# Inputs in two packs, and three key units ahead of the values, in a cross-attention and mixture-of-experts kernel on eight cores

## The chip, the cores and the metric

The kernel runs on 8 cores of one Trainium2 chip. Every core runs the same program on its own data: core 4b + t computes the t-th block of 128 rows of batch b. No core waits for another. The metric is the device time of the slowest core, in microseconds.

## The reference, cut to what matters

```python
# x: (2, 512, 512), ctx: (2, 1024, 512); 16 query heads, 4 key/value heads of 128
def layer(x, ctx, pos_x, pos_ctx):
    xn = layernorm(x)
    q = rope(rms_norm(heads(xn @ Wq.T), q_norm_w), pos_x)
    kv = concat([ctx, xn], axis=1)                         # 1536 keys
    k = rope(rms_norm(heads(kv @ Wk.T), k_norm_w), concat([pos_ctx, pos_x]))
    v = heads(kv @ Wv.T)
    x = x + softmax(q @ k.T * SCALE) @ v @ Wo.T            # key/value heads shared by 4 query heads
    return x + ffn(layernorm(x))                           # 8 experts, top 2, and one shared expert
```

All products up to the router are wanted in nearly full float32 precision. The experts' products are in bfloat16.

## The kernel before, in words

**Tiling.** A core has 12 key tiles of 128 rows: 8 of the context and 4 of x, of which tile 3 (`OWN`) holds its own 128 rows. The first stage projects them into units: `("k", i)` and `("v", i)` for the 12 tiles and `("q", g)` for the four groups of query heads, each 12 matmuls of 128x128 by 128x512. Attention over four groups of heads follows, then the output projection, the router and the experts.

**High and low parts.** Each float32 operand of these products is split in two: ScalarE rounds it to a high part, and VectorE or GpSimd subtracts that from the original to get the low part. `high(i)` (L786) and `low(i)` (L1126) split the row tile i, `key_weights_low` (L1131), `value_weights_low` (L1137 on VectorE, L1017 on GpSimd) and `query_weights_low` (L1143, L1022) the weights, `value_low` (L1187) the values. A unit has high x high, high x low and low x high products (L467, L473, L476), and the first key unit has its own order (`first_keys`, L487 to L492).

**The path of a key unit.** TensorE projects (bank `PROJ.index % 4`); ScalarE squares it with sums (`squares`, L835); GpSimd makes the reciprocal root (`rms`, L1000 and L1002); ScalarE scales it (`normed`, L847); GpSimd makes the table of the tile (`key_tables`, L975, from cosines, sines and the norm weight) and the direct product (`direct`, L1011); VectorE makes the rotated product and adds (`rotate` L1169, `rope` L1178); TensorE turns it (`turn`, L504).

**Angles.** VectorE makes the angles of all tiles in three parts (`angles`, steps L1097 to L1109), ScalarE takes sines (L822), VectorE makes the cosines (`cosines`). `statistics(m)` (L1149) and `normalise_x(m)` (L1158) are the layer norm of the rows of x, with `rsqrt(m)` on GpSimd (L968, L970); TensorE then turns them (`turn_x`, L515).

**What sets the order.** Every engine has a list of steps written out by hand, and works it off strictly in order; semaphores tie the lists together. Loads up to the expert weights are all issued by SP (`load_c`, `load_wq` and plain calls) into one queue, in the order of the program, and SP too waits in order. Row tiles live in a ring `st` of three slots (`SLOT`, `BEFORE`): before, context tiles took slots 0 and 1 in turn, and slot 2 was kept for the own tile and the last one. `craw` is a ring of two raw context tiles, so `load_c(2)` has to wait for `low(0)`. TensorE runs some idle matmuls (L632) at the start and in two places near the end.

Attention (scores from L551) starts when the last projections are there, and from then on the loop over 48 steps, the output projection (L594, L626) and the experts (L713, L752) follow.

## Time and profile before

| | us |
|---|---|
| median of 3 runs | 276.09 |
| lowest and highest run | 275.58, 276.15 |
| the profiled execution | 276.94 |
| its span on the slowest core (core 3) | 274.8 |
| spans of the eight cores | 266.9 to 274.8 |

| engine, core 3 | busy us | share |
|---|---|---|
| TensorE matmul | 244.2 | 89% |
| VectorE | 205.5 | 75% |
| GpSimd | 164.0 | 60% |
| ScalarE | 150.1 | 55% |

The span is the time from the first to the last instruction on a core; some 2 us lie around it in the time of the execution. A busy share is an average over stages: from the start to about 114 to 121 us the projection stage runs, where four engines pass work to each other, and after it attention and the experts, where TensorE has nearly no gap. In a row of the timeline the two numbers in front are start and duration in us, and the bracket at the end is the idle time of the engine before it and what ended it.

### The profile page before, as it was taken

What the parts mean: (1) busy time and instruction counts of PE and PEld (TensorE: products, weight loads), DVE (VectorE), ACT (ScalarE), POOL (GpSimd) and SP (SyncE); (2) the same over time, 40 slices, a digit from 0 to 9 for tenths busy, and PEclk for the clock granted to TensorE, in tenths of its full rate; (3) what the DMA queues carried; (4) which work ended last, traced back from release to release, by engine and by line L of the source; (5) the groups of instructions that cost most, each with busy time, mean ns of one, the idle gap of its engine ahead of it and who ended that gap; (6) DMA issues with size and microseconds to landing.
All of it is one profiled execution on the core that took longest, in us unless ns stands there. A gap on an engine that the chain in (4) does not pass through costs nothing. (4 is left out here: it accounts for less than half of the span.)

```text
span 274.8 us, 3855 instructions; the slowest of 8 cores (266.9 to 274.8 us)
## 1 busy us (share of the span) xinstructions
PE 244.2 (89%) x1194; PEld 190.6 (69%) x1194; DVE 205.5 (75%) x322; ACT 150.1 (55%) x414; POOL 164.0 (60%) x167
## 2 busy tenths in 40 slices
PE   7599859977997699898999999975999988999995
PEld 4378658865885488786888678843887656678883
DVE  2479999966979967987685866489564999766652
ACT  4168673666777637546558563750537578322320
POOL 1068979918999939518767994795536946110000
PEclk9779979999999959999999999996899999999999
DMA  6998152023000000009998040069990899200001
GB/s 164 168 347 220 63 139 93 0 101 131 1 0 0 2 0 0 2 24 272 195 224 281 2 153 0 2 102 162 209 197 0 129 150 197 44 0 0 2 2 38
DMA packets 8451, 26.22 MB, mean 95 GB/s; under 512 B 1392, under 2 KB 2032, under 8 KB 6768
## 3 DMA queue, kind: packets, MB, share of 16 engines
q0 software_dynamic: 1152, 9.44, 20.5%
q1 hardware_dynamic: 7280, 16.54, 20.1%
q8 instruction: 10, 0.16, 0.2%
q14 instruction: 9, 0.07, 0.1%
HBM read 35.15 MB, written 0.26 MB: 129 GB/s over the span
## 5 line engine op out<-in xcount | busy, mean ns | idle before, releaser
L1068 POOL TENSOR_TENSOR work<-work_plain,work 128x512 fp32r<-128x512 f32 x48 | 65.6, 1373 | 32.9 <-ACT work L914 29.3
L1202 DVE TENSOR_REDUCE mx<-banks 128x1 f32<-128x512 f32 (+1 forms) x48 | 31.6, 685 | 22.3 <-PE banks L531 22.2
L911 ACT ACTIVATE work_plain<-banks 128x512 f32<-128x512 f32 x48 | 28.8, 600 | 29.3 <-PE banks L559 29.3
L467 PE MATMUL banks<-work 128*128 128x512 f32 x108 | 31.9, 418 | 1.7 <-ACT work L786 1.7
L476 PE MATMUL banks<-work 128*128 128x512 f32 x108 | 30.1, 400 | 1.0 <-DVE work L1126 1.0
L473 PE MATMUL banks<-work 128*128 128x512 f32 x108 | 30.3, 400 | 0.0
L914 ACT ACTIVATE work<-banks 128x512 fp32r<-128x512 f32 x48 | 28.8, 599 | 0.0
L1264 DVE TENSOR_TENSOR banks<-banks,work_plain 128x512 f32<-128x512 f32 x35 | 24.1, 689 | 1.9 <-ACT work_plain L911 1.7
L467 PEld LDWEIGHTS banks<-work 128*128 128x128 f32 x108 | 20.8, 202 | 6.4 <-issue 2.1
L476 PEld LDWEIGHTS banks<-work 128*128 128x128 f32 x108 | 20.8, 193 | 6.0 <-DVE work L1126 1.4
L1169 DVE TENSOR_TENSOR work_plain<-work_plain 128x256 f32<-128x256 f32 x32 | 22.6, 746 | 2.4 <-ACT work_plain L847 1.6
L473 PEld LDWEIGHTS banks<-work 128*128 128x128 f32 x108 | 20.8, 193 | 5.0 <-DVE work L1137 0.4
L1011 POOL TENSOR_TENSOR work_plain<-work_plain 128x512 f32<-128x512 f32 x16 | 22.4, 1404 | 2.9 <-ACT work_plain L847 2.6
L576 PE MATMUL banks<-work,kv 128*128 128x512 f32 x48 | 20.2, 421 | 3.6 <-POOL work L1068 3.4
L835 ACT ACTIVATE work_plain<-banks 128x128 f32<-128x128 f32 x64 | 17.0, 295 | 9.1 <-PE banks L476 7.7
L551 PE MATMUL banks<-q,kv 128*128 128x512 f32 x48 | 21.2, 442 | 0.0
L847 ACT ACTIVATE work_plain<-banks,rr 128x128 f32<-128x128 f32 x64 | 18.4, 380 | 4.5 <-POOL rr L1002 1.8
L786 ACT ACTIVATE kv<-banks 128x512 fp32r<-128x512 f32 x24 | 14.6, 619 | 10.9 <-PE banks L476 7.3
L573 PE MATMUL banks<-work,kv 128*128 128x512 f32 x48 | 19.5, 407 | 0.6 <-ACT work L914 0.6
L552 PE MATMUL banks<-q,kv 128*128 128x512 f32 x48 | 19.3, 402 | 0.0
L574 PE MATMUL banks<-work,kv 128*128 128x512 f32 x48 | 19.1, 398 | 0.0
L553 PE MATMUL banks<-q,kv 128*128 128x512 f32 x48 | 19.1, 397 | 0.0
(161 smaller groups left out, 551.0 us busy)
## 6 DMA issues: line engine op xcount, KB each, us to landing
kv<-in_wexp POOLq DMA_DIRECT2D x6, 1152.0 KB, 19.2
kv_plain<-in_wq SPq DMA_DIRECT2D x4, 1024.0 KB, 8.1
work_plain<-in_wo SPq DMA_DIRECT2D x4, 1024.0 KB, 10.8
work<-in_wexp POOLq DMA_DIRECT2D x2, 1152.0 KB, 23.3
q_plain<-in_ctxt SPq DMA_DIRECT2D x8, 256.0 KB, 4.2
work_plain<-in_sw SPq DMA_DIRECT2D x1, 1536.0 KB, 28.4
kv_plain<-in_wk SPq DMA_DIRECT2D x4, 256.0 KB, 4.9
kv_plain<-in_wv SPq DMA_DIRECT2D x4, 256.0 KB, 10.0
```

The lines of the kernel that those rows point to most:

```text
L467: pe.matmul(ps, high[:, c], weights[:, 0, c], start=(c == 0), stop=False)
L473: pe.matmul(ps, high[:, c], weights[:, 1, c], start=False, stop=False)
L476: mm = pe.matmul(ps, low[:, c], weights[:, 0, c], start=False, stop=(c == DC - 1))
L551: pe.matmul(ps_s[s % RING], kh[:, g, keys], q[:, g, 0], start=True, stop=False)
L576: pe.matmul(ps_o, vh[:, g, keys], pl[:, s % RING], start=False, stop=(kt == KT - 1)).then_inc(pv_mm, 1)
L911: act.activation(p[:, s % RING], ps_s[s % RING], ACT.Exp, scale=SCALE).then_inc(p_done, 1)
L914: act.activation(ph[:, s % RING], ps_s[s % RING], ACT.Exp, scale=SCALE).then_inc(ph_done, 1)
L1011: pool.tensor_tensor(per_head(kr[:, u % 2]), per_head(kn[:, u % 2]), table(kind, i)[:, 0:1, :].broadcast_to([P, REP, HD]), ALU.mult)\
L1068: pool.tensor_tensor(pl[:, s % RING], p[:, s % RING], ph[:, s % RING].bitcast(F32), ALU.subtract)\
L1169: dve.tensor_tensor(rot[:, :, a], src[:, :, b], table(kind, i)[:, 1:2, a].broadcast_to([P, REP, HALF]), ALU.mult)\
L1202: dve.tensor_reduce(mx[:, g % 2, heads[0]:heads[1], c:c + 1].rearrange("p h a -> p (h a)"), ps_m[max_bank(j)][:, 0:count * n].rearrange("p ...
L1264: dve.tensor_tensor(acc[:, g % 2] if last else ps_acc, p[:, (s - 1) % RING] if kt == 1 else ps_acc, p[:, s % RING], ALU.add).then_inc(acc_ ...
```

## The change

Four things are done together.

- The seven small constant inputs come as two: `early` (positions, inverse frequencies, the two norm weights; 332 float32 per partition) and `late` (identity, router weights, expert bias, the matrix for ties; 232 float32). The names `posi`, `invf`, `normw`, `idt`, `gatew`, `ebias` and `earlier` become views of them. The waits on the old semaphores become waits on `first_loaded` and `second_loaded`.
- SP issues `load_c(1)`, the first pack and `load_c(2)` ahead of the four wv loads; the second pack stands where the identity was.
- `first_keys` takes the products chunk by chunk of the weights as they come, instead of all high x high products first.
- The ring gives context tiles 0, 1 and 2 a slot each, so `high(2)` needn't wait for units of tile 0. TensorE projects k0, k1, k2, v0, v1, v2, k3 instead of k0, k1, v0, v1, k2, k3, v2, and the lists of ScalarE, VectorE and GpSimd change with it.

```diff
@@ -36,13 +37,13 @@
 C_TILES = tuple(i for i in range(KT) if i not in X_TILES)
 LAST = KT - 1
 
-SLOT = {i: (2 if i in (OWN, LAST) else i % 2 if i < OWN else (i - 1) % 2) for i in range(KT)}
+SLOT = {i: (i if i < OWN else 0 if i in (OWN, LAST) else 1 + i % 2) for i in range(KT)}
 
 BEFORE = {i: max((j for j in range(i) if SLOT[j] == SLOT[i]), default=None) for i in range(KT)}
 
 
 PROJ = [
-    ("k", 0), ("k", 1), ("v", 0), ("v", 1), ("k", 2), ("k", 3), ("v", 2), ("v", 3), ("q", 0), ("v", 4), ("k", 4),
+    ("k", 0), ("k", 1), ("k", 2), ("v", 0), ("v", 1), ("v", 2), ("k", 3), ("v", 3), ("q", 0), ("v", 4), ("k", 4),
     ("k", 5), ("v", 5), ("k", 6), ("k", 7), ("v", 6), ("q", 1), ("k", 8), ("v", 7), ("q", 2), ("v", 8), ("k", 9),
     ("q", 3), ("k", 10), ("k", 11), ("v", 9), ("v", 10), ("v", 11),
 ]
...
@@ -399,22 +402,17 @@
                 load_c(0)
                 for c in range(DC):
                     sp.dma_start(wraw[0][:, c], wk[:, c]).then_inc(wk_loaded[c], 16)
-                sp.dma_start(posi[:, :], pos).then_inc(const_loaded, 16)
-                sp.dma_start(invf[:, :], inv_freq).then_inc(const_loaded, 16)
                 load_c(1)
-                sp.dma_start(nw[:, :, 0, :], normw).then_inc(nw_loaded, 16)
+                sp.dma_start(first[:, :], early).then_inc(first_loaded, 16)
+                load_c(2)
                 for c in range(DC):
                     sp.dma_start(wraw[1][:, c], wv[:, c]).then_inc(wv_loaded[c], 16)
                 sp.dma_start(xres[:, :], x[:, 0]).then_inc(x_loaded[0], 16)
-                sp.dma_start(idt[:, :], ident).then_inc(idt_loaded, 16)
-                load_c(2)
+                sp.dma_start(second[:, :], late).then_inc(second_loaded, 16)
                 load_wq(0)
                 load_c(3)
                 sp.dma_start(xring[:, 1], x[:, 1]).then_inc(x_loaded[1], 16)
                 load_wq(1)
-                sp.dma_start(gatew[:, :, :], gate).then_inc(small_loaded, 16)
-                sp.dma_start(ebias[:, :], expert_bias).then_inc(small_loaded, 16)
-                sp.dma_start(earlier[:, :, :], before).then_inc(small_loaded, 16)
                 load_c(4)
 
                 sp.wait_ge(x_turned, 1)
...
@@ -482,20 +480,20 @@
                     ps, weights = bank("k", 0), wkv[:, 0]
                     high, low = st[:, SLOT[0], 0], st[:, SLOT[0], 1]
                     pe.wait_ge(st_high, 1)
+                    pe.wait_ge(st_low, 1)
                     for c in range(DC):
                         pe.wait_ge(w_high, c + 1)
                         pe.matmul(ps, high[:, c], weights[:, 0, c], start=(c == 0), stop=False)
-                    pe.wait_ge(st_low, 1)
-                    for c in range(DC):
                         pe.matmul(ps, low[:, c], weights[:, 0, c], start=False, stop=False)
+                        if c:
+                            pe.matmul(ps, high[:, c - 1], weights[:, 1, c - 1], start=False, stop=False)
                         pe.wait_ge(w_low, c + 1)
-                        mm = pe.matmul(ps, high[:, c], weights[:, 1, c], start=False, stop=(c == DC - 1))
-                    mm.then_inc(unit_mm, 1)
+                    pe.matmul(ps, high[:, DC - 1], weights[:, 1, DC - 1], start=False, stop=True).then_inc(unit_mm, 1)
 
                 def turn(kind, i):
                     u = UNIT[kind, i]
                     if u == 0:
-                        pe.wait_ge(idt_loaded, 16)
+                        pe.wait_ge(second_loaded, 16)
                     pe.wait_ge(rope_done, u + 1)
                     if u >= 2:
                         pe.wait_ge(k_low, u - 1)
...
@@ -638,8 +636,8 @@
                 first_keys()
 
                 for step, *what in (
-                    (project, "k", 1), (project, "v", 0), (project, "v", 1), (turn_x, 0), (project, "k", 2),
-                    (project, "k", 3), (project, "v", 2), (turn_x, 1), (turn, "k", 0), (turn, "k", 1),
+                    (project, "k", 1), (project, "k", 2), (project, "v", 0), (project, "v", 1), (turn_x, 0),
+                    (project, "v", 2), (project, "k", 3), (turn_x, 1), (turn, "k", 0), (turn, "k", 1),
                     (project, "v", 3), (project, "q", 0), (project, "v", 4), (project, "k", 4), (project, "k", 5),
                     (project, "v", 5), (project, "k", 6), (turn, "k", 2), (project, "k", 7), (turn, "k", 3),
                     (turn, "q", 0), (project, "v", 6), (project, "q", 1), (project, "k", 8), (turn, "k", 4),
...
@@ -872,12 +870,12 @@
 
                 for step, *what in (
                     (high, 0), (key_weights_high, 0), (key_weights_high, 1), (key_weights_high, 2),
-                    (key_weights_high, 3), (high, 1), (value_weights_high, 0), (value_weights_high, 1),
+                    (key_weights_high, 3), (high, 1), (high, 2), (value_weights_high, 0), (value_weights_high, 1),
                     (value_weights_high, 2), (value_weights_high, 3), (squares, "k", 0), (sines, 0),
-                    (squares, "k", 1), (normed, "k", 0), (high, 2), (query_weights_high, 0, 0), (normed, "k", 1),
-                    (query_weights_high, 0, 1), (value_high, 0), (high, 3), (value_high, 1), (high, 4),
-                    (query_weights_high, 0, 2), (squares, "k", 2), (query_weights_high, 0, 3), (squares, "k", 3),
-                    (normed, "k", 2), (sines, 1), (value_high, 2), (normed, "k", 3), (high, 5),
+                    (squares, "k", 1), (normed, "k", 0), (query_weights_high, 0, 0), (normed, "k", 1),
+                    (squares, "k", 2), (query_weights_high, 0, 1), (value_high, 0), (high, 3), (normed, "k", 2),
+                    (value_high, 1), (query_weights_high, 0, 2), (high, 4), (query_weights_high, 0, 3),
+                    (value_high, 2), (sines, 1), (squares, "k", 3), (high, 5), (normed, "k", 3),
                     (turned_high, "k", 0), (turned_high, "k", 1), (value_high, 3), (squares, "q", 0),
                     (query_weights_high, 1, 0), (query_weights_high, 1, 1), (value_high, 4), (normed, "q", 0),
                     (query_weights_high, 1, 2), (query_weights_high, 1, 3), (high, 6), (squares, "k", 4),
...
@@ -975,7 +973,7 @@
                         last = pool.tensor_tensor(
                             tabs[:, j, a].rearrange("p (a d) -> p a d", a=2),
                             src[:, i:i + 1, :].broadcast_to([P, 2, HALF]),
-                            nw[:, k, a].rearrange("p (a d) -> p a d", a=2), ALU.mult)
+                            (normw, nw)[a][:, k].rearrange("p (a d) -> p a d", a=2), ALU.mult)
                     last.then_inc(tabs_done, 1)
 
                 def key_tables(i):
...
@@ -1030,15 +1028,15 @@
                 pool.memset(ones[:, :], 1.0).then_inc(made, 1)
                 pool.wait_ge(made, 2)
                 pool.tensor_scalar(minus[:, :], ones[:, :], -1.0, None, ALU.mult).then_inc(made, 1)
-                pool.wait_ge(nw_loaded, 16)
-                pool.tensor_scalar(nw[:, :, 1, 0:HALF], nw[:, :, 0, HALF:HD], -1.0, None, ALU.mult).then_inc(nw_rot, 1)
-                pool.tensor_copy(nw[:, :, 1, HALF:HD], nw[:, :, 0, 0:HALF]).then_inc(nw_rot, 1)
+                pool.wait_ge(first_loaded, 16)
+                pool.tensor_scalar(nw[:, :, 0:HALF], normw[:, :, HALF:HD], -1.0, None, ALU.mult).then_inc(nw_rot, 1)
+                pool.tensor_copy(nw[:, :, HALF:HD], normw[:, :, 0:HALF]).then_inc(nw_rot, 1)
                 pool.wait_ge(nw_rot, 2)
 
                 for step, *what in (
                     (value_weights_low, 1), (value_weights_low, 3), (rms, "k", 0), (rsqrt, 0), (rms, "k", 1),
-                    (key_tables, 0), (direct, "k", 0), (query_weights_low, 0, 1), (key_tables, 1), (rsqrt, 1),
-                    (direct, "k", 1), (rms, "k", 2), (query_weights_low, 0, 3), (rms, "k", 3), (rsqrt, 2),
+                    (key_tables, 0), (direct, "k", 0), (rms, "k", 2), (query_weights_low, 0, 1), (key_tables, 1), (rsqrt, 1),
+                    (direct, "k", 1), (query_weights_low, 0, 3), (rms, "k", 3), (rsqrt, 2),
                     (key_tables, 2), (direct, "k", 2), (key_tables, 3), (query_tables,), (key_tables, 4),
                     (direct, "k", 3), (rms, "q", 0), (key_tables, 5), (query_weights_low, 1, 1),
                     (query_weights_low, 1, 3), (rms, "k", 4), (rms, "k", 5), (direct, "q", 0), (rms, "k", 6),
...
@@ -1087,7 +1085,7 @@
                     a, whole = ang[:, tiles], turns[:, tiles]
                     round_up = 1.5 * 2.0 ** 23
                     if k == 0 and first == 0:
-                        dve.wait_ge(const_loaded, 32)
+                        dve.wait_ge(first_loaded, 16)
                         dve.tensor_copy(posf[:, :], posi[:, :]).then_inc(pos_f, 1)
                         dve.wait_ge(pos_f, 1)
                     for step in range(first, last):
...
@@ -1219,10 +1217,10 @@
 
                 for step, *what in (
                     (low, 0), (key_weights_low, 0), (key_weights_low, 1), (key_weights_low, 2),
-                    (key_weights_low, 3), (angles, 0, 0, 3), (low, 1), (angles, 0, 3, 4), (value_weights_low, 0),
+                    (key_weights_low, 3), (low, 1), (angles, 0, 0, 3), (low, 2), (angles, 0, 3, 4), (value_weights_low, 0),
                     (angles, 0, 4, 6), (value_weights_low, 2), (angles, 0, 6, 7), (statistics, 0),
                     (angles, 0, 7, 8), (angles, 1, 0, 2), (cosines, 0), (angles, 1, 2, 4), (normalise_x, 0),
-                    (angles, 1, 4, 6), (low, 2), (query_weights_low, 0, 0), (rotate, "k", 0), (statistics, 1),
+                    (angles, 1, 4, 6), (query_weights_low, 0, 0), (rotate, "k", 0), (statistics, 1),
                     (rope, "k", 0), (low, 3), (value_low, 0), (query_weights_low, 0, 2), (rotate, "k", 1),
                     (value_low, 1), (low, 4), (angles, 1, 6, 7), (rope, "k", 1), (angles, 1, 7, 8),
                     (normalise_x, 1), (angles, 2, 0, 1), (statistics, 2), (cosines, 1), (value_low, 2),
...
@@ -1423,18 +1421,17 @@
         "wv": chunked(i["L0_xattn_Wv"]),
         "wq": np.stack([chunked(w) for w in i["L0_xattn_Wq"].reshape(KVH, REP * HD, D)]),
         "wo": i["L0_xattn_Wo"].reshape(D, KVH, REP, HD).transpose(1, 3, 2, 0),
-        "normw": across(np.stack([i["L0_xattn_k_norm_w"], i["L0_xattn_q_norm_w"]])),
-        "inv_freq": across(np.float32(1.0) / np.float32(10000.0) ** (np.arange(0, HD, 2, dtype=np.float32) / np.float32(HD))),
-        "ident": np.eye(P, dtype=np.float32),
+        "late": np.concatenate([np.eye(P, dtype=np.float32), chunked(i["L0_ffn_gate_w"]).reshape(P, DC * E),
+                                across(i["L0_ffn_expert_bias"]),
+                                across(np.tril(np.ones((E, E), np.float32), -1).reshape(-1))], axis=1),
         "wexp": np.concatenate([up_weight(i["L0_ffn_w1"]).reshape(E, P, -1), up_weight(i["L0_ffn_w3"]).reshape(E, P, -1),
                                 down_weight(i["L0_ffn_w2"]).reshape(E, P, -1)], axis=2),
         "sw13": np.stack([up_weight(i["L0_ffn_sw1"]), up_weight(i["L0_ffn_sw3"])], axis=1),
         "sw2": down_weight(i["L0_ffn_sw2"]),
-        "gate": chunked(i["L0_ffn_gate_w"]),
-        "expert_bias": across(i["L0_ffn_expert_bias"]),
-        "before": across(np.tril(np.ones((E, E), np.float32), -1)),
     }
     laid = {name: np.ascontiguousarray(a) for name, a in laid.items()}
+    inv_freq = np.float32(1.0) / np.float32(10000.0) ** (np.arange(0, HD, 2, dtype=np.float32) / np.float32(HD))
+    constants = np.concatenate([inv_freq, i["L0_xattn_k_norm_w"], i["L0_xattn_q_norm_w"]]).astype(np.float32)
     maps = []
     for core in range(CORES):
         b, t = divmod(core, XB)
```

## Rows read from the trace of the kernel before

**Rows 1.** List of cores: span, mean granted clock of TensorE.
```profile
core 0: 266.9 us, clock 0.981
...
core 3: 274.8 us, clock 0.957
```

**Rows 2.** Score matmuls' line on cores 0 and 3: count, ns, first to last start.
```profile
L551 PEld LDWEIGHTS banks<-q,kv x48: 187/188/332, 113.7 to 222.5; 128*128 128x128 f32 x48
...
L551 PEld LDWEIGHTS banks<-q,kv x48: 187/188/337, 120.6 to 230.3; 128*128 128x128 f32 x48
```

**Rows 3.** Timeline of VectorE on core 3, around the first angles' end.
```profile
16.91 1.64 DVE L1105 SCALAR_TENSOR_TENSOR q_plain<-q_plain 128x128 f32<-128x128 f32 x2
...
20.17 0.28 DVE L1105 SCALAR_TENSOR_TENSOR q_plain<-q_plain 128x128 f32<-128x128 f32 x1
20.37 0.68 DVE L1149 BATCH_NORM_STATS2 stats<-xres 128x6 f32<-128x512 f32 x1
...
21.18 0.19 DVE L1109 TENSOR_SCALAR q_plain<-q_plain 128x128 f32<-128x128 f32 x1
```

**Rows 4.** Timeline of VectorE on core 0: the same clamp, and the sixth L1126.
```profile
17.30 0.20 DVE L1109 TENSOR_SCALAR q_plain<-q_plain 128x128 f32<-128x128 f32 x1
...
39.26 0.95 DVE L1126 TENSOR_TENSOR work<-q_plain,work 128x512 fp32r<-128x512 f32 x1
```

**Rows 5.** DMA issues of core 3: count, KB, us from issue to landing.
```profile
invf<-in_inv_freq SPq DMA_DIRECT2D x1, 32.0 KB, 9.1
...
xres<-in_x SPq DMA_DIRECT2D x1, 256.0 KB, 8.5
...
q_plain<-in_ctxt SPq DMA_DIRECT2D x1, 256.0 KB, 8.0
```

**Rows 6.** Timeline of SP on core 3: when these were issued.
```profile
3.52 0.43 SPq L403 DMA_DIRECT2D invf<-in_inv_freq  x1
...
9.81 0.62 SPq L408 DMA_DIRECT2D xres<-in_x  x1
...
11.21 0.59 SPq L387 DMA_DIRECT2D q_plain<-in_ctxt  x1
```

**Rows 7.** Timeline of ScalarE on core 3: the last chunk of key weights.
```profile
10.54 0.63 ACT L786 ACTIVATE work<-kv_plain 128x512 fp32r<-128x512 f32 x1 [2.61 <-DMA kv_plain<-in_wk]
```

**Rows 8.** Timeline of GpSimd on core 3.
```profile
28.07 1.48 POOL L1022 TENSOR_TENSOR work<-kv_plain,work 128x512 fp32r<-128x512 f32 x1
...
33.14 0.29 POOL L1000 TENSOR_SCALAR sse<-ss 128x4 f32<-128x4 f32 x1
...
38.91 0.31 POOL L968 TENSOR_SCALAR vare<-mv 128x1 f32<-128x1 f32 x1 [1.14 <-DVE mv L1151]
...
39.86 0.99 POOL L975 TENSOR_TENSOR work_plain<-work_plain 128x128 f32<-128x128 f32 x2
```

**Rows 9.** Timeline of ScalarE on core 3, later.
```profile
34.60 1.14 ACT L847 ACTIVATE work_plain<-banks,rr 128x128 f32<-128x128 f32 x4 [1.47 <-POOL rr L1002]
37.11 0.42 ACT L822 ACTIVATE q_plain<-q_plain 128x256 f32<-128x256 f32 x1 [1.36 <-DVE q_plain L1109]
...
57.56 0.52 ACT L822 ACTIVATE q_plain<-q_plain 128x384 f32<-128x384 f32 x1 [4.41 <-DVE q_plain L1109]
```

**Rows 10.** Timeline of VectorE on core 3, later.
```profile
31.23 0.68 DVE L1143 TENSOR_TENSOR work<-kv_plain,work 128x512 fp32r<-128x512 f32 x1
...
41.06 2.13 DVE L1169 TENSOR_TENSOR work_plain<-work_plain 128x256 f32<-128x256 f32 x2
43.12 0.95 DVE L1126 TENSOR_TENSOR work<-q_plain,work 128x512 fp32r<-128x512 f32 x1
```

**Rows 11.** Timeline of VectorE on core 1: clamp, query weights, sixth L1126.
```profile
20.25 0.20 DVE L1109 TENSOR_SCALAR q_plain<-q_plain 128x128 f32<-128x128 f32 x1
...
25.92 1.11 DVE L1143 TENSOR_TENSOR work<-kv_plain,work 128x512 fp32r<-128x512 f32 x1 [1.62 <-ACT work L786]
...
42.40 0.95 DVE L1126 TENSOR_TENSOR work<-q_plain,work 128x512 fp32r<-128x512 f32 x1
```

34 lines of the change are left out of this document (18 added, 16 removed).

## The prediction

> **What bounds the kernel now.** I read the list of cores first. The time is that of the slowest core, and the eight differ: core 0 takes 266.9 us, core 3 takes 274.8 us [rows 1]. Where does that difference arise? The first score matmul (L551) starts attention, at 113.7 us on core 0 and 120.6 us on core 3 [rows 2]. From there to the end they need 153.2 and 154.2 us. So attention and the expert part take nearly the same time on every core, the spread is made in the projection stage, and so is nearly all that this change can alter.
>
> Next I read the VectorE timeline of that stage. One moment sets the clock for all that follows. I call it T: the clamp at L1109 that ends the first part of the angles. It is at 21.18 us on core 3, and right before it stand the statistics of the core's own rows [rows 3]. From T to `low(5)` (the sixth L1126) core 0 needs 39.26 - 17.30 = 21.96 us [rows 4] and core 3 needs 43.12 - 21.18 = 21.94 us [rows 3, 10]. These cores got their data nearly 4 us apart and then ran in step, so this stretch is a fixed chain of VectorE, GpSimd and ScalarE work that TensorE doesn't set. What does set T? On core 3 `xres` is issued at 9.81 and lands 8.5 us later, at 18.3 [rows 5, 6]. The wv chunks, queued ahead of it, have to be split before the statistics can run; the two angle steps at 16.91 take 1.64 us while GpSimd splits wv as well [rows 3]. T thus follows the landing of wv and x.
>
> **The change part by part.**
>
> *Context tile 2 ahead of wv and x.* The three key units need `ctx2` early, so its 256 KB now stand ahead of the four wv loads and `xres` in the one queue of SP. Before, it was issued at 11.21 and landed 8.0 us later, at 19.2, against 18.3 for `xres` [rows 5, 6]. In those 0.9 us the queue moved ident (64 KB) and ctx2 (256 KB), so ctx2 alone is 256/320 x 0.9 = 0.7 us of queue. That is what wv and x come later by, on a queue that has something to move all the time. The issue itself costs nothing more: the wait that SP now has ahead of wv, and ahead of all its later loads, is for `low(0)`, VectorE's first work, which is done before wk has landed, while the queue still holds loads. Against it, wv and x lose two small transfers ahead of them.
>
> *The packs.* The positions, inverse frequencies and norm weights (three DMAs, 166 KB) become one (170 KB); identity, gate, bias and `earlier` (four) become one. On core 3 the last wk chunk is ready at 10.54 [rows 7] and the inverse frequencies at 3.52 + 9.1 = 12.6 [rows 5, 6], with 38 KB between them. At the 0.9 us for 320 KB above, 38 KB should take 0.1 us. The excess is 2.0 us on this core if all of it is due to short rows; I count it at 0.2, since a burst of slow traffic is as good a reason, and keep 2.0 as the other bound. Term for T: +0.7 - 0.2 = **+0.5 us**, from -1.3 to +0.9. The Trainium skill, "DMA: Bandwidth & Descriptors", section Specifications, has a rule against my choice: it wants rows of at least 512 bytes for full speed, which the packs reach (1328 and 928 bytes) and the 48-byte positions didn't. By that rule the first rival below is the likelier one.
>
> *First keys.* The multiplies of one weight chunk are taken together as it lands, so behind the last chunk stand 4 multiplies, not 9. That ends unit k0 one to two us earlier. It is worth nothing: `squares(k, 0)` isn't what T waits for. I count 0.
>
> *`low(2)` and `high(2)` ahead of the angles.* This takes one split (at most the 0.95 us of its like) from behind T. [rows 4] I still count 0, because the next gate is `rotate(k, 0)`, which waits for GpSimd's key tables, and those for the sines behind T. If ctx2 is late it only waits in place of the wv split that stands next. The earlier tables (one DMA) are no gate either.
>
> *`rms(k, 2)` ahead of two GpSimd steps.* GpSimd is occupied from T on. `rms(k, 2)` (from 33.14 until ScalarE goes on at 34.60, so 1.46 us) moves to where `query_weights_low(0, 1)` starts at 28.07 [rows 8, 9]. ScalarE now has `normed(k, 2)` ahead of its third chunk of query weights. It can start when the rms ends, 28.07 + 1.46 = 29.5, and needs 1.14 us for its four parts [rows 9]. Then come `value_high(1)` and the chunk, two copies of 0.63 [rows 7], so the chunk is ready at 31.9. VectorE takes it at 31.23 without a wait [rows 10], so now it waits 0.7. Part of it comes back, since VectorE no longer has `low(2)` beside GpSimd's tables. I take **+0.3 us**, from 0 to +0.7.
>
> *`squares(k, 3)` behind `sines(1)`.* Before, the squares were done when ScalarE sat idle for 1.36 us ahead of the sines at 37.11 [rows 9]. Now the squares wait for the sines, which wait for the second part of the angles. Queued behind on ScalarE are `high(5)` and `normed(k, 3)`; on GpSimd `rms(k, 3)`, and behind it `rsqrt(2)`, the tables of tile 2 and `direct(k, 2)`. The sum: two sines of 0.42 from 37.11 and four squares, taken at the 1.14 us of `normed` [rows 9], give 39.1; the rms, 1.46 as above, gives 40.5; `rsqrt(2)` takes 0.95 (38.91 to 39.86) and the tables 0.99 [rows 8], which gives 42.5. VectorE turned k2 at 41.06 [rows 10], so it comes 1.4 us late, and GpSimd has idled. A cushion exists: waits here are partly made up. On core 1 the query weights came late, VectorE idled 1.62 us at 25.92, and yet T to `low(5)` is 42.40 - 20.25 = 22.15 us [rows 11], only 0.2 more than on the others. What is late next is `sines(2)` at 57.56, with which ScalarE idled 4.41 us for VectorE [rows 9], so what VectorE loses here reaches the next stage. I take half of 1.4, **+0.7 us**, from 0 to +1.4. The cushion has a page: the Trainium skill, "SBUF — State Buffer", section "SBUF: two separate sides", says VectorE (with two SBUF inputs) and GpSimd take one port pair by turns, as an exclusive lock. By it the engine that doesn't wait runs faster; the trace agrees: one angle step of this size takes 0.28 us at 20.17, and two took 1.64 at 16.91 [rows 3]. It would make this term nearly 0, and that is the second rival.
>
> *Slots, banks, units.* The ring still has three slots. Tile i waits for tile i - 2 as before, and tile 3 now waits for units k0 and v0, which are long done. v1 now uses the bank of k0 and waits for `normed(k, 0)`, soon behind T; TensorE then still ends v2 and k3 before the second turn of x, which waits for VectorE. I count 0.
>
> The sum is +0.5 + 0.3 + 0.7 = **+1.5 us**. The profiled execution took 276.94 us (span 274.8), so 278.4 by it. The median of the runs shown is 276.09, 0.85 lower; the steps are the same there, so I forecast **277.6 us**.
>
> **The rivals.**
>
> *Faster: the short rows cost what core 3 shows.* The place is the queue from the last wk chunk to wv. The full excess of 2.0 us goes on the slowest core, ctx2 gives back 0.7, so T falls by 1.3. With the cushion whole, nothing is added behind it: 276.1 - 1.3 = 274.8. It decides once the packs save more than 0.7 us of queue plus what is lost behind T. For it: the slowest core is the one that has the 2 us hole. Against it: a hole seen once fits a burst of the neighbours' traffic as well.
>
> *No change: the cushion.* T moves by +0.5 or less and the waits behind it are made up as on core 1, at 0.2. The time is 276.1 + 0.5 = 276.6 or less. For it: rows 11. Against it: in the changed order GpSimd idles too, so work is pushed back on both.
>
> *The change doesn't do what it says.* ctx2 lands no earlier than v0 needs wv, so k2 isn't really ahead and TensorE idles as before. That alters nothing behind T and has the time of the case above.
>
> *Much slower: clock.* The mean clock of core 3 is 0.957 against 0.981 on core 0 [rows 1]; on 274.8 us that is 0.024 x 274.8 / 0.5 = 13 us more at half speed. A longer idle stretch of TensorE before the second turn of x could give part of such a dip, say a quarter of it, to a core that is already late. Of 3.3 us at half speed half is lost, 1.6 us, on top of 1.5: 279.2.
>
> **How the numbers follow.** About 0.2% (0.55 us) is what a measurement of this kernel can tell from no change. Chances: forecast 0.50, much slower 0.08, no change and "doesn't do it" together 0.17, faster 0.25. So slower 0.58, same 0.17, faster 0.25. The terms' own bounds give 276.1 - 1.3 = 274.8 up to 276.1 + 0.9 + 0.7 + 1.4 = 279.1. The range is 274.9 to 279.1. The forecast's own range is 276.7 to 278.6.
>
> **What would show it.** Right: `xres` lands later against the last wk chunk than before, T to `low(5)` exceeds 22.3 us on most cores, ScalarE waits at `normed(k, 2)` for GpSimd, and GpSimd shows an idle time of 2 us or more ahead of `rms(k, 3)`. From L551 to the end still 153.2 us. Wrong: T is earlier on most cores; or the hole between wk and the first pack closes on all of them; or T to `low(5)` is still 21.9. If the time moves by more than the shift of L551, the cause lies in the clock behind it, of which nothing is forecast here.

## The result, and the profile after

| | before | after |
|---|---|---|
| median of 20 runs each, us | 276.12 | 277.40 |
| the profiled execution, us | 276.94 | 277.28 |
| its span on the slowest core, us | 274.8 (core 3) | 275.2 (core 6) |
| mean of the eight spans, us | 270.3 | 273.2 |

The ratio after to before is 1.0045, with a 95% interval of 1.0023 to 1.0066, so the change costs 1.3 us. The two profiled executions differ by less on the slowest core, and by 2.9 us in the mean of the cores. I read both, and judge by means over the eight cores wherever one core alone could mislead.

The list of cores of the kernel after (span, mean granted clock of TensorE):

```profile
core 0: 271.8 us, clock 0.969
...
core 6: 275.2 us, clock 0.957
```

It answers to [rows 1]. The first score matmul, as in [rows 2] (its line is L549 now; lines from some L450 on are 2 lower than before), on core 0 and then on core 6:

```profile
L549 PEld LDWEIGHTS banks<-q,kv x48: 187/188/336, 118.5 to 227.4; 128*128 128x128 f32 x48
...
L549 PEld LDWEIGHTS banks<-q,kv x48: 187/188/337, 121.8 to 230.7; 128*128 128x128 f32 x48
```

From there to the end both need 153.3 and 153.4 us, as core 0 did before. All that moved lies ahead of attention. Core 7 of the kernel after shows the forecast's steps well. First VectorE: the clamp T, the third chunk of query weights, `normalise_x(2)`, `rotate(k, 2)` and `low(5)`, as in [rows 3, 4, 10]:

```profile
21.36 0.19 DVE L1107 TENSOR_SCALAR q_plain<-q_plain 128x128 f32<-128x128 f32 x1
...
31.53 0.69 DVE L1141 TENSOR_TENSOR work<-kv_plain,work 128x512 fp32r<-128x512 f32 x1 [0.82 <-ACT work L784]
...
40.99 0.67 DVE L1156 TENSOR_SCALAR work_plain<-work_plain,mv,rstd 128x512 f32<-128x512 f32 x1 [0.94 <-POOL rstd L968]
42.06 1.86 DVE L1167 TENSOR_TENSOR work_plain<-work_plain 128x256 f32<-128x256 f32 x2 [0.41 <-POOL work_plain L973]
43.85 0.95 DVE L1124 TENSOR_TENSOR work<-q_plain,work 128x512 fp32r<-128x512 f32 x1
```

From T to `low(5)` these are 43.85 - 21.36 = 22.49 us, against 21.94; on the eight cores they are 22.46 to 22.53 us. ScalarE, as in [rows 9], waits for GpSimd at `normed(k, 2)`, and then for the angles:

```profile
29.34 1.15 ACT L845 ACTIVATE work_plain<-banks,rr 128x128 f32<-128x128 f32 x4 [0.82 <-POOL rr L1000]
...
36.83 0.42 ACT L820 ACTIVATE q_plain<-q_plain 128x256 f32<-128x256 f32 x1 [3.80 <-DVE q_plain L1107]
```

GpSimd, as in [rows 8], stands idle for 2.96 us ahead of `rms(k, 3)`:

```profile
34.00 1.71 POOL L1020 TENSOR_TENSOR work<-kv_plain,work 128x512 fp32r<-128x512 f32 x1
38.67 0.27 POOL L998 TENSOR_SCALAR sse<-ss 128x4 f32<-128x4 f32 x1 [2.96 <-ACT work_plain L833]
```

The last place is one that the forecast didn't speak of: `statistics(3)` on VectorE, some 44 us after T. Core 6, before and then after:

```profile
63.86 0.69 DVE L1149 BATCH_NORM_STATS2 stats<-work_plain 128x6 f32<-128x512 f32 x1 [3.46 <-DMA work_plain<-in_x]
```

```profile
66.76 0.69 DVE L1147 BATCH_NORM_STATS2 stats<-work_plain 128x6 f32<-128x512 f32 x1 [4.41 <-DMA work_plain<-in_x]
```

VectorE waits for the last tile of x, and SP's timeline on the same core after shows why it is late: it stands in the queue behind context tile 7 and 1 MB of query weights, and context tile 7 may only be issued once `low(6)` is done.

```profile
57.26 0.33 SPq L390 DMA_DIRECT2D q_plain<-in_ctxt  x1
57.69 0.55 SPq L400 DMA_DIRECT2D kv_plain<-in_wq  x1
58.28 0.62 SPq L426 DMA_DIRECT2D work_plain<-in_x  x1
```

TensorE then idles for VectorE ahead of its turns of keys, and the granted clock falls behind that. Its waits and its windows on core 6 after:

```profile
69.01 0.63 PE L502 MATMUL banks<-second,work_plain 128*128 128x128 f32 x4 [3.87 <-DVE kv L1192]
```

```profile
66.00:70.00 4.00, 0.99 (x7) 0.94 (x8) 3.20 (x6) 0.69 (x2) 2.15 (x3) 1.00 0.01 4
70.00:74.00 4.00, 4.00 (x12) 3.13 (x11) 4.00 (x7) 1.42 (x5) 3.83 (x6) 0.57 0.02 4
```

In the windows the number third from the right is the granted clock: 0.57 in 70 to 74 us, where half is the lower level of 1.2 GHz. The idle ahead of the turn was 2.91 us on this core before, and from 0.93 to 2.91 us over the eight cores; after, it is 2.30 to 4.59 us. Such a half-speed stretch stands there on six cores after, on two before; but it stands on six also with the packs alone and with the first keys alone, which keep the old order of units, so the count is no mark of the change.

Where the time went, as means over the eight cores of one profiled execution each. Every figure is a difference of starts or landings read from the timelines as above; "queue" runs from the landing of the last wk chunk to that of `xres`, "x[3]" is the idle time ahead of `statistics(3)`. Cores of some executions had a lower clock over long stretches of the later part, whatever the kernel, and there the last column is left out.

| kernel | queue | T | T to `low(5)` | T to `low(6)` | x[3] | T to `low(8)` | T to first score |
|---|---|---|---|---|---|---|---|
| before | 7.30 | 19.35 | 21.97 | 35.10 | 2.46 | 50.96 | 97.60 |
| after | 7.79 | 20.18 | 22.48 | 35.23 | 4.05 | 52.98 | 99.66 |
| after, once more | 8.21 | 20.01 | 22.64 | 35.66 | 3.16 | 52.59 | |
| packs alone | 6.76 | 19.34 | 21.99 | 35.03 | 3.03 | 51.82 | 98.91 |
| ctx2 alone | 7.93 | 19.71 | 21.94 | 35.08 | 2.93 | 51.56 | 98.25 |
| first keys alone | 7.43 | 19.06 | 21.93 | 34.92 | 3.04 | 51.60 | 98.18 |
| before, squares(k, 3) late | 7.27 | 18.28 | 23.03 | 35.68 | 2.39 | 51.32 | |
| after, squares(k, 3) ahead | 8.07 | 19.62 | 21.47 | 34.46 | 2.84 | 51.02 | 97.52 |
| after, both key steps back | 8.12 | 19.97 | 25.79 | 38.70 | 3.39 | 55.63 | |
| before, x[3] early | 7.69 | 19.53 | 21.94 | 35.09 | 0 | 49.80 | |
| the same once more | 7.54 | 19.24 | 21.97 | 34.96 | 0 | 50.20 | |
| after, x[3] early | 7.92 | 20.66 | 23.08 | 35.87 | 0 | 50.47 | |
| before, packs, x[3] early | 7.51 | 19.83 | 21.98 | 35.05 | 0 | 49.67 | 96.00 |
| after, squares ahead, x[3] early | 8.21 | 19.06 | 21.60 | 34.78 | 0 | 49.40 | |

### The profile page after: what moved, and what is told of

It reads as the page before. It is cut to its first block and busy times, and to the rows that moved or that the text cites. A ratio compares the mean times of both kernels' runs of the same rounds, so it can differ in the third digit from the quotient of the medians.

```text
span 275.2 us, 3853 instructions; the slowest of 8 cores (270.1 to 275.2 us)
## 1 busy us (share of the span) xinstructions
PE 243.8 (89%) x1194; PEld 191.2 (69%) x1194; DVE 203.6 (74%) x322; ACT 150.0 (54%) x414; POOL 162.7 (59%) x167
## 5 line engine op out<-in xcount | busy, mean ns | idle before, releaser
L465 PEld LDWEIGHTS banks<-work 128*128 128x128 f32 x108 | 21.0, 203 | 6.1 <-ACT work_plain L845 1.5
L1009 POOL TENSOR_TENSOR work_plain<-work_plain 128x512 f32<-128x512 f32 x16 | 23.3, 1460 | 2.9 <-ACT work_plain L845 2.6
L471 PEld LDWEIGHTS banks<-work 128*128 128x128 f32 x108 | 21.3, 197 | 4.9
L474 PEld LDWEIGHTS banks<-work 128*128 128x128 f32 x108 | 20.9, 193 | 4.7
L1167 DVE TENSOR_TENSOR work_plain<-work_plain 128x256 f32<-128x256 f32 x32 | 21.4, 709 | 3.2 <-ACT work_plain L845 1.6
L574 PE MATMUL banks<-work,kv 128*128 128x512 f32 x48 | 20.0, 416 | 3.6 <-POOL work L1066 3.1
L549 PE MATMUL banks<-q,kv 128*128 128x512 f32 x48 | 21.1, 439 | 0.0
L571 PE MATMUL banks<-work,kv 128*128 128x512 f32 x48 | 19.3, 402 | 0.6 <-ACT work L912 0.6
L784 ACT ACTIVATE work<-kv_plain 128x512 fp32r<-128x512 f32 x24 | 15.0, 648 | 8.0 <-DMA kv_plain<-in_wk 5.3
L551 PE MATMUL banks<-q,kv 128*128 128x512 f32 x48 | 19.1, 398 | 0.0
```

Of the source, the lines that this page charges most:

```text
L465: pe.matmul(ps, high[:, c], weights[:, 0, c], start=(c == 0), stop=False)
L471: pe.matmul(ps, high[:, c], weights[:, 1, c], start=False, stop=False)
L474: mm = pe.matmul(ps, low[:, c], weights[:, 0, c], start=False, stop=(c == DC - 1))
L549: pe.matmul(ps_s[s % RING], kh[:, g, keys], q[:, g, 0], start=True, stop=False)
L784: return act.activation(dst, src, ACT.Copy)
L1009: pool.tensor_tensor(per_head(kr[:, u % 2]), per_head(kn[:, u % 2]), table(kind, i)[:, 0:1, :].broadcast_to([P, REP, HD]), ALU.mult)\
```

## The experiments

**The packs alone**, on the kernel before:

```diff
-                sp.dma_start(posi[:, :], pos).then_inc(const_loaded, 16)
-                sp.dma_start(invf[:, :], inv_freq).then_inc(const_loaded, 16)
                 load_c(1)
-                sp.dma_start(nw[:, :, 0, :], normw).then_inc(nw_loaded, 16)
+                sp.dma_start(first[:, :], early).then_inc(first_loaded, 16)
...
-                sp.dma_start(idt[:, :], ident).then_inc(idt_loaded, 16)
+                sp.dma_start(second[:, :], late).then_inc(second_loaded, 16)
```

> The kernel before with the seven small inputs in two packs, and nothing else moved: the first pack stands where the norm weights stood, the second where the identity stood. If short rows cost little (my count of 0.2 us of queue), T (end of the first angles, 19.4 us as the mean of the eight cores before) falls by 0.2 us or less and the time stays within 0.2% of before. If they cost what the hole of core 3 shows (2 us), T falls by 1 us or more on most cores and the time by 0.3 to 0.5%.

**Context tile 2 early, alone**, on the kernel before:

```diff
                 sp.dma_start(nw[:, :, 0, :], normw).then_inc(nw_loaded, 16)
+                load_c(2)
                 for c in range(DC):
...
-                load_c(2)
                 load_wq(0)
```

> The kernel before with only the load of context tile 2 moved ahead of the four wv loads. Theory of the queue: x of the own tile lands some 0.7 us later against the last wk chunk, T is later by 0.5 to 0.9 us on the mean of the cores, everything behind T keeps its 21.9 us to low(5), and the time rises by 0.2 to 0.3%. Rival: wv and x have slack, T stays, and the time is the same.

The ratios to the kernel before are 0.9902 (0.9725 to 1.0079) and 0.9966 (0.9836 to 1.0096), too wide to say anything. The queue says more. It is 7.27 to 7.69 us, mean 7.45, in the five executions with the old loads at this place; 6.76 and 7.51, mean 7.14, in the two with packs; 7.93 with ctx2 early; and 7.79 to 8.21, mean 8.05, in the six with both. So the two together cost 8.05 - 7.45 = 0.60, with no overlap between the groups, and ctx2 alone 0.48. The packs alone show 0.3 us less, not 2.0, but beside ctx2 they show 0.1 more; with a spread of 0.4 between executions of one order, their gain isn't resolved. T itself didn't move with the packs alone (19.34 against 19.35) and rose by 0.36 us with ctx2 alone, less than the 0.5 to 0.9 expected. Neither part alone changed T to `low(5)`.

**The order of the first unit's products alone**, on the kernel before:

```diff
                     pe.wait_ge(st_high, 1)
+                    pe.wait_ge(st_low, 1)
                     for c in range(DC):
                         pe.wait_ge(w_high, c + 1)
                         pe.matmul(ps, high[:, c], weights[:, 0, c], start=(c == 0), stop=False)
-                    pe.wait_ge(st_low, 1)
-                    for c in range(DC):
                         pe.matmul(ps, low[:, c], weights[:, 0, c], start=False, stop=False)
```

> The kernel before with the changed order of the first unit's products alone. Theory: k0 ends 1 to 2 us earlier against the last wk chunk, and the clamp, the clamp to low(5) (21.9 to 22.0 us) and the clamp to low(8) (49.5 to 52 us, by the landing of the last x tile) stay as before. Rival (k0's end gates the rotation of k0 and so the chain): the clamp to low(5) is 21.6 us or less.

Core 7's last product of k0 before, and then with this edit:

```profile
15.50 0.63 PE L492 MATMUL banks<-work 128*128 128x512 f32 x1
```

```profile
13.27 0.39 PE L493 MATMUL banks<-work 128*128 128x512 f32 x1
```

It starts 2.2 us earlier, 0.6 of which is the earlier last split of key weights (11.30 against 11.91), and the products of the last one take 0.39 us each, not 0.63. The granted clock of that microsecond is 1.00, but the record has 1.00 for the products of 0.63 us before as well, so what made them faster stays open. T to `low(5)` is 21.93 us: worth nothing, as counted.

**`squares(k, 3)` behind the sines, alone on the kernel before:**

```diff
-                    (query_weights_high, 0, 2), (squares, "k", 2), (query_weights_high, 0, 3), (squares, "k", 3),
-                    (normed, "k", 2), (sines, 1), (value_high, 2), (normed, "k", 3), (high, 5),
+                    (query_weights_high, 0, 2), (squares, "k", 2), (query_weights_high, 0, 3),
+                    (normed, "k", 2), (sines, 1), (squares, "k", 3), (value_high, 2), (normed, "k", 3), (high, 5),
```

> The kernel before with only squares(k, 3) put behind sines(1). By my step, T to low(5) grows from 21.9 by 0.7 us (0 to 1.4). To the end it counts the same if the loss is kept, and nothing if T to low(6) stays at 35.1 us as in both kernels.

T to `low(5)` rises by 1.06 us, T to `low(6)` by 0.58, so half of it stays. The ratio is 1.0043 (0.9982 to 1.0105).

**And put ahead of them in the kernel after:**

```diff
-                    (value_high, 2), (sines, 1), (squares, "k", 3), (high, 5), (normed, "k", 3),
+                    (value_high, 2), (squares, "k", 3), (sines, 1), (high, 5), (normed, "k", 3),
```

> The changed kernel with squares(k, 3) taken back ahead of sines(1) on ScalarE, all else kept. Theory of the prediction (the squares' wait behind the sines costs about 0.7 us of the chain): the clamp to low(5) falls from 22.5 to 21.7 to 22.0 us, and GpSimd idles under 2 us ahead of rms(k, 3). Rival (with three key units first, k3 is itself projected too late, so that ScalarE waits for TensorE at these squares and the sines go late instead): the clamp to low(5) is 22.5 us or more and ScalarE shows an idle time ahead of the squares that PE ends.

The theory of the prediction holds and the rival falls. Core 7, VectorE (T and `low(5)`), then ScalarE (the squares and the sines), then GpSimd (`rms(k, 3)`):

```profile
20.50 0.19 DVE L1107 TENSOR_SCALAR q_plain<-q_plain 128x128 f32<-128x128 f32 x1
...
41.95 0.94 DVE L1124 TENSOR_TENSOR work<-q_plain,work 128x512 fp32r<-128x512 f32 x1
```

```profile
32.77 0.28 ACT L833 ACTIVATE work_plain<-banks 128x128 f32<-128x128 f32 x1 [0.61 <-PE banks L474]
...
35.96 0.42 ACT L820 ACTIVATE q_plain<-q_plain 128x256 f32<-128x256 f32 x1 [2.05 <-DVE q_plain L1107]
```

```profile
34.93 0.29 POOL L998 TENSOR_SCALAR sse<-ss 128x4 f32<-128x4 f32 x1
```

TensorE does end k3 a little late, by 0.61 us, but ScalarE then still idles for 2.05 us for the angles, so the squares fit in for nothing, and GpSimd has no idle time ahead of `rms(k, 3)`. T to `low(5)` is 21.45 us here and 21.47 in the mean: 1.01 less than after, and 0.50 less than before. Of the 1.01 us, 35.23 - 34.46 = 0.77 are still there at `low(6)`.

**Both key steps back in the kernel after** (`rms(k, 2)` behind `direct(k, 1)`, `normed(k, 2)` and `squares(k, 3)` ahead of the sines):

```diff
-                    (squares, "k", 2), (query_weights_high, 0, 1), (value_high, 0), (high, 3), (normed, "k", 2),
+                    (squares, "k", 2), (query_weights_high, 0, 1), (value_high, 0), (high, 3),
...
-                    (value_high, 2), (sines, 1), (squares, "k", 3), (high, 5), (normed, "k", 3),
+                    (normed, "k", 2), (squares, "k", 3), (sines, 1), (value_high, 2), (high, 5), (normed, "k", 3),
...
-                    (key_tables, 0), (direct, "k", 0), (rms, "k", 2), (query_weights_low, 0, 1), (key_tables, 1), (rsqrt, 1),
+                    (key_tables, 0), (direct, "k", 0), (query_weights_low, 0, 1), (key_tables, 1), (rsqrt, 1),
-                    (direct, "k", 1), (query_weights_low, 0, 3), (rms, "k", 3), (rsqrt, 2),
+                    (direct, "k", 1), (rms, "k", 2), (query_weights_low, 0, 3), (rms, "k", 3), (rsqrt, 2),
```

> The changed kernel with rms(k, 2), normed(k, 2) and squares(k, 3) in the places that they had before. By my steps T to low(5) falls from 22.5 us to 21.9 or less, and the time by 0.5 us. If what is lost there is made up before low(6) anyway, T to low(6) stays at 35.1 and the time doesn't change.

This was a plain miss: T to `low(5)` became 25.8 us, 3.3 longer. Core 7, ScalarE and then TensorE:

```profile
34.02 1.14 ACT L845 ACTIVATE work_plain<-banks,rr 128x128 f32<-128x128 f32 x4 [3.32 <-POOL rr L1000]
```

```profile
35.21 2.08 PE L465 MATMUL banks<-work 128*128 128x512 f32 x4 [4.12 <-ACT work_plain L845]
```

With three key units first, k2 and k3 are units 2 and 6 and share bank 2. So k3 can't start until `normed(k, 2)` has read k2, and TensorE stands for 4.12 us. The new order of units needs k2 to be read early, and for that `rms(k, 2)` has to move up as well.

Up to that place the run still tells two steps apart. In it `low(2)` is gone from behind T while `rms(k, 2)` stands where it stood before, and up to there VectorE's list behind T differs from that before by this split alone. The second `normalise_x` starts 15.31 us after T, against 15.85 before and 15.36 after (means of the eight cores). So taking `low(2)` away gained 0.54 us, and moving `rms(k, 2)` up cost 0.05.

**The last tile of x ahead of context tile 7 and the fourth query weights**, first on the kernel before, then the same edit on the kernel after, then again on the kernel before beside the kernel after run once more:

```diff
                 load_c(6)
+                sp.wait_ge(x_turned, 2)
+                sp.dma_start(xring[:, 1], x[:, 3]).then_inc(x_loaded[3], 16)
                 load_c(7)
                 load_wq(3)
-                sp.wait_ge(x_turned, 2)
-                sp.dma_start(xring[:, 1], x[:, 3]).then_inc(x_loaded[3], 16)
```

> The kernel before with the load of the last x tile issued ahead of context tile 7 and the last query weights, instead of behind them. In the profile of the changed kernel VectorE idles 3.5 to 4.6 us for this load ahead of the last statistics, before 2.6 us. Theory of the late x: this idle goes, TensorE no longer idles 2 to 4 us at 62 to 68 us, and the time falls by 2 us or more (0.7%). Rival: the load only hides another wait (turned k2 behind GpSimd and ScalarE), and the time falls by under 0.5 us.

> The changed kernel with the same move. If the change lost its time at the landing of the last x tile, this kernel ties with the kernel before under the same move, to 0.2%. If it lost it earlier (T later by 0.5 and the lists by 0.5 us), it stays 0.3 to 0.5% behind that one, though both are faster than the kernel before.

> The kernel before with the last x tile loaded ahead of context tile 7 and the last query weights, timed again since the earlier comparison was too wide. T to L551 was 95.7 to 96.8 us on the cores with a steady clock against 96.4 to 99.4 before, so the time should fall by 1 to 2 us (0.4 to 0.7%).

> The changed kernel once more, for a second profile beside the others. Theory of the late x: x[3] lands more than 7.5 us after its issue where the two cores of a pair (0 and 1, 2 and 3, 4 and 5, 6 and 7) issue it within 1 us of each other, and TensorE then idles over 3 us and falls to 1.2 GHz for 3.6 us. Rival: the longer landing comes with the changed kernel whatever the spacing.

The mechanism shows without fail: the tile lands in 3.5 us instead of 6.4 to 8.1, VectorE's idle time is gone on every core, and T to `low(8)` falls by 0.8 to 1.2 us on the kernel before and by 2.5 on the kernel after. The times don't show it. The ratios are 1.0035 (0.9894 to 1.0176), 1.0114 (0.9991 to 1.0237), 0.9965 (0.9924 to 1.0005) and, for the kernel after, 1.0043 (0.9933 to 1.0153), each across 1. So it stays open too whether the kernel after loses its time at this load or ahead of it.

Of what was expected of the kernel after once more, the landings came: 7.55 to 8.10 us in the two pairs whose cores issue within 1 us of each other, 6.4 to 6.8 in the other two. TensorE's idle time behind them is 2.5 to 3.0 us in those two pairs, not over 3 throughout.

**The same edit with the packs, on the kernel before**, the version that these runs point to:

> The kernel before with the two packs and with the load of the last x tile ahead of context tile 7 and the fourth query weights. Theory (the two gains seen one by one add up): from the last wk chunk to the landing of xres about 6.5 us (7.1 before), the clamp at 18.9 or earlier, the clamp to low(8) 49.7 to 50.4 us against 51.0 before, no idle time of VectorE ahead of statistics(3), the first score 1 to 2 us earlier than before on most cores; time 0.993 to 0.998 of the kernel before. Rival (a later wait takes the place of the one removed, or the slowest core of each execution is slow for another reason, its clock): the first score earlier by less than 0.5 us, time within 0.2% of the kernel before.

Its median is 272.48 us beside 275.22 for the kernel before on the same chip, a ratio of 0.9899 (0.9859 to 0.9938). It is faster than the kernel before. VectorE on core 6 at `statistics(3)`, and the list of cores:

```profile
61.16 0.68 DVE L1124 TENSOR_TENSOR work<-q_plain,work 128x512 fp32r<-128x512 f32 x1
61.76 0.69 DVE L1147 BATCH_NORM_STATS2 stats<-work_plain 128x6 f32<-128x512 f32 x1
```

```profile
core 0: 271.6 us, clock 0.969
...
core 5: 267.9 us, clock 0.968
```

There is no wait, and none of the eight cores has the half-speed stretch between 54 and 80 us. T to the first score is 1.60 us shorter. The gain in time is 2.7 us, more than expected, and its interval lies wholly below that of the kernel after (1.0023 to 1.0066, in another comparison with the kernel before; the two weren't timed beside each other). The packs' share was not seen in its queue (7.51 us), so which part earned the last us stays open.

**Both cures in the kernel after** (squares ahead, x[3] early):

> The changed kernel with squares(k, 3) ahead of sines(1) and with the load of the last x tile ahead of context tile 7 and the fourth query weights. Theory (the changed kernel's loss is these two places and no more): the clamp to low(5) 21.5 us, to low(8) 49.0 to 49.6, no idle time of VectorE ahead of statistics(3), time 0.986 to 0.994 of the kernel before. Rival (three key units ahead and the earlier context tile 2 cost something of their own later on): the clamp to low(8) 50 us or more, time above 0.996.

T to `low(8)` is 49.40 us, the shortest of all, and one core (5, with 50.70) takes the mean out of a narrow band of 48.9 to 49.6. So behind T the order of the kernel after costs nothing of its own up to `low(8)` once the two places are mended; what its loads cost ahead of T stays. There is no ratio for it, so neither its expected gain over the kernel before nor whether it beats the version above was measured.

## Why the prediction was right in its number, and where its steps were not

The forecast was 277.6 us, +1.5; the median is 277.4, +1.3. The parts of the sum, each by its mean over the cores:

| step | forecast, us | measured, us | by |
|---|---|---|---|
| T: ctx2 ahead, packs | +0.5 | +0.60 of queue, +0.83 of T | means of six executions and of five |
| first keys | 0 | 0 | T to `low(5)` 21.93 |
| `low(2)` away from behind T, `rms(k, 2)` up | 0 + 0.3 | -0.50 (-0.54 and +0.05) | 21.47 - 21.97 (15.31 - 15.85 and 15.36 - 15.31) |
| `squares(k, 3)` behind the sines | +0.7 | +1.01 | 22.48 - 21.47 |
| behind `low(6)` | 0 | +0.6, in the pair of profiles +1.6 | wait for x[3] |

*Context tile 2 and the packs.* Right in sign, and in size for the queue; ctx2 alone gave 0.48 for 0.7, and the -0.2 of the packs isn't resolved. T moved by more: it is 19.92 us in the six executions with both and 19.09 in the five with the old loads, 0.83 later, and still inside the term's own bounds. The rest is that the last wk chunk lands later, at 10.09 us against 9.74. The prediction had no term for that, and whether the packs do it or chance stays open: it is 10.13 and 10.53 us in the two executions with the packs and without ctx2. The rival of the short rows falls: 0.3 us at best on an average of cores, where it wanted over 0.7, and so does its bound of 2.0. The rule on rows of 512 bytes, which the prediction took from the Trainium skill, "DMA: Bandwidth & Descriptors", section Specifications, isn't borne out or refuted by these runs; 38 KB of short rows are too little to pay for ctx2.

*`rms(k, 2)` ahead and `low(2)`.* Here two steps failed. The first is "I still count 0, because the next gate is `rotate(k, 0)`": the gate wasn't fixed. With `low(2)` gone, the key table of tile 0 takes GpSimd 1.35 us on core 7 (24.79 to 26.14), not 1.81 (24.26 to 26.07), and `rotate(k, 0)` starts 4.89 us after T, not 5.35:

```profile
24.26 1.81 POOL L975 TENSOR_TENSOR work_plain<-work_plain 128x128 f32<-128x128 f32 x2
26.17 1.87 DVE L1169 TENSOR_TENSOR work_plain<-work_plain 128x256 f32<-128x256 f32 x2 [0.42 <-POOL work_plain L975]
```

```profile
24.79 0.93 POOL L973 TENSOR_TENSOR work_plain<-work_plain,first 128x128 f32<-128x128 f32 x1
25.69 0.45 POOL L973 TENSOR_TENSOR work_plain<-work_plain 128x128 f32<-128x128 f32 x1
26.25 1.85 DVE L1167 TENSOR_TENSOR work_plain<-work_plain 128x256 f32<-128x256 f32 x2 [0.84 <-POOL work_plain L973]
```

That gain counted as 0 is 0.54 us. The second is the +0.3 for `rms(k, 2)`. VectorE does wait 0.82 us for the third chunk of query weights, where 0.7 was forecast, and the chunk starts 31.53 - 21.36 = 10.17 us after T against 10.05 in [rows 3, 10]. But moving the rms up also moves `direct(k, 1)` on GpSimd back, from 10.49 to 11.27 us after T on core 7, and so out from beside `rotate(k, 1)`. Core 7 before, then after, `rotate(k, 1)`:

```profile
31.47 1.85 DVE L1169 TENSOR_TENSOR work_plain<-work_plain 128x256 f32<-128x256 f32 x2
```

```profile
32.14 0.75 DVE L1167 TENSOR_TENSOR work_plain<-work_plain 128x256 f32<-128x256 f32 x2
```

From its start to that of the next step are 1.77 us on each core before and 0.67 on each core after; with the rms back in its old place they are 1.74. `low(4)`, which now runs beside `direct(k, 1)`, takes 1.17 us instead of 0.67. The second `normalise_x` stands 15.36 us after T against 15.85, so the rms cost 0.05 in all. How steps fall beside each other can also turn out badly: on six cores of the later executions with the new order the chunk started another 0.5 us later and `rotate(k, 1)` took 2.86 us, which lifts the mean T to `low(5)` of the kernel after to 22.64 and, with x[3] early, to 23.08.

*`squares(k, 3)`.* The mechanism is the one named, down to the idle GpSimd, and the term is 1.01 us, between the 0.7 taken and the bound of 1.4. Halving it for the cushion was too kind: if the delay was the 1.4 us of the sum, 0.4 of it came back. By the lock of the port that VectorE and GpSimd share (the Trainium skill, "SBUF — State Buffer", section "SBUF: two separate sides") the term would have been near 0, the second rival. The trace shows a little of it, `rotate(k, 2)` in 1.86 us on core 7 beside 2.13 in [rows 10], and the runs show that it isn't enough here; `rotate(k, 1)` above shows a larger case. `rotate(k, 2)` stands 20.70 us after T on core 7 against 19.88 on core 3 before. That "what VectorE loses here reaches the next stage" holds for three quarters of it by the 0.77 us at `low(6)`, and for half of it, 0.58 of 1.06, in the kernel before with these squares late.

*What was left out.* The sum has no term for anything behind `low(6)`, and no reason for leaving it out. The whole shift of the first score is 119.84 - 116.95 = 2.9 us in the mean of the cores: 0.8 from T, 0.1 up to `low(6)`, and 1.9 behind it, of which the wait for the last x tile is 1.6. The rows that the prediction reads end at 58 us. Part of these 1.6 us is chance of the execution: the wait is 2.39 to 3.04 us, mean 2.77, in five executions of kernels that keep the old order of units, and 2.84, 3.16, 3.39 and 4.05, mean 3.36, in four with the new one: 0.6 more, with a spread nearly as large. Whether the change itself lengthens it stays open. With 0.6 for it, 0.8 for T and 0.1 from T to `low(6)` the sum is 1.5 us, near the 1.3 of the medians. So the number was close partly by luck: a gain that was missed (0.5 where +0.3 was counted) stood against three losses, two of them (T and the squares) sized too low and one not seen.

*The rivals.* No change: T moved by over 0.5 and the squares' wait wasn't made up. That k2 isn't really ahead: it is, as ScalarE's `normed(k, 2)` at 29.34, 8.0 us after T, shows against 34.60 - 21.18 = 13.4 before. Much slower by the clock: its first step did come, at the place that it named. TensorE's idle time ahead of the second turn of x grew from 2.81 to 3.67 us in the mean of the cores, and the half-speed stretch there from 3.4 us on seven cores to 3.4 us on three and 6.8 us on five. Core 3 before and then after, the turn and the windows:

```profile
37.59 1.11 PE L515 MATMUL banks<-idt,work_plain 128*128 128x128 f32 x4 [2.90 <-DVE work_plain L1158]
34.00:38.00 4.00, 1.10 (x6) 0.64 (x5) 4.00 (x8) 2.03 (x7) 3.60 (x4) 0.90 0.25 66
38.00:42.00 4.00, 4.00 (x20) 3.67 (x19) 3.93 (x9) 2.96 (x8) 2.84 (x5) 0.68 0.86 240
```

```profile
36.43 1.12 PE L513 MATMUL banks<-second,work_plain 128*128 128x128 f32 x4 [3.74 <-DVE work_plain L1156]
34.00:38.00 4.00, 1.57 (x8) 1.57 (x9) 3.94 (x8) 2.05 (x11) 1.04 (x2) 0.62 0.51 166
38.00:42.00 4.00, 4.00 (x14) 3.38 (x13) 2.65 (x6) 2.34 (x7) 3.66 (x7) 0.53 0.44 163
```

What failed is its cost: T to `low(6)` is 35.29 us in the mean of the five cores with 6.8 us at half speed and 35.13 in that of the other three, not 1.6 us more. Behind the later stretch, at 65 to 74 us, nothing is lost either: `low(8)` to the first score is 46.64 us before and 46.68 after. The sign of the clock, that time moves by more than the shift of L551, didn't come.

## What to carry to other kernels

When a step that waits is moved ahead in one engine's list, look for what is queued behind it on every engine, and price it at its full delay; one list entry (`squares(k, 3)` on the wrong side of the sines) cost 1.0 us, twice what the rest of the change gave behind T. A step that moves on one engine also changes which steps of two engines run beside each other: a wait of 0.82 us cost nearly nothing, as `rotate(k, 1)` behind it took 0.67 us instead of 1.77. And read on past the place of the change: 2.5 to 4 us of VectorE's idle time hung on one transfer of 256 KB, in a queue behind 1.25 MB that could wait, and moving that one call, with the packs, gave 1.0%.

## What the hardware showed unasked

The landing of the last x tile goes with what the neighbour does. Each core's timeline counts from its own first instruction, so that the eight start together is assumed here. Over nine executions with the old place of that load (36 pairs of cores 0/1, 2/3, 4/5, 6/7) it lands after 7.6 us in the mean where the two cores issue it within 1 us of each other (32 landings, 6.4 to 9.1) and after 6.5 us where they are 2 us or more apart (26 landings, 5.3 to 8.2); the correlation over pairs is -0.68. Paired otherwise, the same landings give -0.36 (cores two apart) and -0.04 to -0.19 (four other pairings), so it is the neighbour that counts. The windows of cores 4 and 5 of the kernel after, issues 0.78 us apart (last three numbers: granted clock, share of the DMA engines' time, GB/s):

```profile
60.00:61.00 1.00, 0.73 (x6) 0.41 (x4) 0.56 (x1) 1.00 (x4) 0.91 (x2) 1.00 1.10 279
61.00:62.00 1.00, 0.93 (x4) 0.83 (x5) 0.73 (x2) 1.00 (x9) 1.00 (x2) 1.00 1.11 338
62.00:63.00 1.00, 1.00 (x7) 0.81 (x6) 0.00 (x0) 0.45 (x2) 0.92 (x2) 1.00 1.04 160
...
60.00:61.00 1.00, 0.57 (x5) 0.33 (x3) 0.00 (x0) 1.00 (x7) 0.21 (x1) 1.00 1.19 31
61.00:62.00 1.00, 0.15 (x1) 0.18 (x2) 0.78 (x2) 1.00 (x6) 0.92 (x2) 1.00 0.30 78
62.00:63.00 1.00, 1.00 (x5) 0.83 (x6) 0.51 (x1) 1.00 (x7) 1.00 (x2) 1.00 1.00 244
```

And core 0 before, whose neighbour issued 3.8 us later:

```profile
56.00:57.00 1.00, 0.39 (x4) 0.15 (x2) 0.42 (x1) 1.00 (x4) 0.77 (x2) 1.00 1.02 399
57.00:58.00 1.00, 0.79 (x4) 0.69 (x5) 0.87 (x2) 1.00 (x10) 1.00 (x2) 1.00 1.05 408
```

Together the two cores moved 310, 416 and 404 GB/s in these three microseconds, about what one alone moves. Over the whole burst, 3.2 MB in the 9.2 us from the first packet to the last, it is 344 GB/s for the two, and 379 for cores 6 and 7 (3.1 MB in 8.3 us), with 631 in their best microsecond. In 60 to 61 us core 5 moved 31 GB/s while its DMA engines show a share of 1.19: a full share is no sign of a full rate. The Trainium skill, "HBM Reference", section "Specifications (TRN2)", has the two cores of a domain share its bandwidth, with about 358 GB/s for each when both stream. The trace agrees that they slow each other, but over these bursts it shows about that much for the two together.
